# DLRM tower on one core: layers run per tile, a tenth table selected on chip from the third unit on, a ring of 28 gathered rows

### What does this kernel compute?

```python
e  = stack([tbl_t[ids[:, t]] for t in range(26)], axis=1)     # 2048 x 26 x 128
sd = einsum('bfd,bd->bf', e, dense)                           # 26 products
ss = einsum('bfd,bgd->bfg', e, e)                             # 325 pairs are used
h  = concatenate([dense, sd, ss[:, iu, ju], dense], axis=1)   # 2048 x 607
h  = maximum(h @ W_top1 + b_top1, 0)                          # 512
h  = maximum(h @ W_top2 + b_top2, 0)                          # 256
y  = h @ W_top3                                               # 1
```

### Which lines change?

Table 6 is put behind the nine tables on chip: all ten are loaded and split at the start, units 0 and 1 still select nine and gather table 6, units 2 to 7 select ten. A tile then has 17 or 16 gathered rows, in five or four lots. The ring has 28 row blocks. The layers run for each tile alone (128 samples a matmul, where seven units had 256): those of tile T in step T+2, one piece at each of slots 1 to 7; tile 14's in the last slot of step 16 and tile 15's behind it. The second pair of product batches is at slot 2 of the step, where it was at slot 4. The sum of two weight blocks (`w1d`), with its wait for all weights, moves on VectorE from before step 1 to the start of step 2. The order of id loads, stores and loads on the DMA queue is changed to suit, and tables land in nine buffers instead of six.

```diff
-SELECTED = [7, 12, 13, 18, 20, 22, 23, 24, 25]
+CHOICE = [25, 24, 23, 22, 20, 18, 13, 12, 7, 6]
+PER_UNIT = [9, 9] + [10] * 6
+NS = len(CHOICE)
...
-LOT_AT = {0: 0, 2: 1, 3: 2, 5: 3, 6: 4}
+LOT_AT = {4: [0, 2, 4, 6], 5: [0, 2, 3, 5, 6], 6: [0, 1, 3, 4, 6, 7]}
...
-ROWS_RING = 40
+ROWS_RING = 28
...
-    return {0: (0, 1), SLOTS // 2: (2, 3)}.get(m, ())
+    return {0: (0, 1), 2: (2, 3)}.get(m, ())
...
-for _u in range(UNITS - 2):
-    for _p, _at in enumerate([(3, 4), (3, 6), (4, 0), (4, 2), (4, 4), (4, 6), (5, 0)]):
-        PIECE_AT.setdefault((2 * _u + _at[0], _at[1]), []).append((_u, _p))
-
+for _T in range(TILES - 2):
+    for _p in range(PIECES):
+        PIECE_AT.setdefault((_T + 2, _p + 1), []).append((_T, _p))
 for _p in range(PIECES):
-    PIECE_AT.setdefault((TILES, SLOTS - 1), []).append((UNITS - 2, _p))
+    PIECE_AT.setdefault((TILES, SLOTS - 1), []).append((TILES - 2, _p))
...
-        RAWS = 6
-        raws = [eT[:, 2:4, :, :, :].rearrange("p t q i f -> p (t q i f)")[:, k * CELLS * P:(k + 1) * CELLS * P]
-                for k in range(RAWS)]
+        raws = [flat[:, k * CELLS * P:(k + 1) * CELLS * P] for flat, count in (
+                    (eT[:, 2:4, :, :, :].rearrange("p t q i f -> p (t q i f)"), 6),
+                    (gram[:, :, :, :, :].rearrange("p b i g q -> p (b i g q)"), 3)) for k in range(count)]
+        RAWS = len(raws)
...
-                if u >= 2:
-                    sp.wait_ge(layer_ready, PIECES * (u - 2) + L1)
+                if T >= 4:
+                    sp.wait_ge(layer_ready, PIECES * (T - 4) + L1)
...
-                u = (s + 1) // 2
-                if s % 2 == 1 and u < UNITS:
-                    for k in range(3, NS - 1):
-                        load_spread(NS * u + k)
-                elif s % 2 == 0 and u < UNITS:
-                    load_spread(NS * u + NS - 1)
-                    if u + 1 < UNITS:
-                        for k in range(3):
-                            load_spread(NS * (u + 1) + k)
+                u, half = (s + 1) // 2, s % 2 == 0
+                ahead = [] if u >= UNITS else [(u, k) for k in range(3, PER_UNIT[u])] if not half else \
+                    [(u + 1, k) for k in range(3)] if u + 1 < UNITS else []
+                cut = 2 if half else 3
+                for u, k in ahead[:cut]:
+                    load_spread(u, k)
                 store(s - 1)
+                if not half:
+                    for u, k in ahead[cut:-1]:
+                        load_spread(u, k)
                 bring_back(s - 1)
...
+                for u, k in ahead[cut:] if half else ahead[cut:][-1:]:
+                    load_spread(u, k)
...
             for h in range(PARTS_RING):
                 make_part(1, h)
-            dve.wait_ge(w_in, 16 * WEIGHTS)
-            nc.vector.tensor_tensor(w1d[:, :], w1x[:, 0, :], w1x[:, 1, :], ALU.add).then_inc(w1d_ready, 1)
-            dve.wait_ge(w1d_ready, 1)
 
             for s in range(1, TILES + 1):
+                if s == 2:
+                    dve.wait_ge(w_in, 16 * WEIGHTS)
+                    nc.vector.tensor_tensor(w1d[:, :], w1x[:, 0, :], w1x[:, 1, :], ALU.add).then_inc(w1d_ready, 1)
...
-                    nc.tensor.matmul(bank[:, 0:n], w1d[:, p * P:(p + 1) * P],
-                                     xT[:, u % X_RING, first:first + n], start=True, stop=False)
+                    nc.tensor.matmul(bank[:, 0:P], w1d[:, p * P:(p + 1) * P],
+                                     xT[:, u % X_RING, first:first + P], start=True, stop=False)
                     if p == 0:
-                        for T in range(2 * u + first // P, 2 * u + (first + n) // P):
-                            pe.wait_ge(pairs_in[T % 4], 16 * len(LOADS) * (T // 4 + 1))
+                        pe.wait_ge(pairs_in[job % 4], 16 * len(LOADS) * (job // 4 + 1))
...
-            for job in range(UNITS - 1, JOBS):
-                for p in range(PIECES):
-                    layer(job, p)
+            for p in range(PIECES):
+                layer(TILES - 1, p)
```

More of the change, by code:

```diff
@@ L30 @@
 USED = HALF + PAIR * FIELDS
-SELECTED = [7, 12, 13, 18, 20, 22, 23, 24, 25]
-GATHERED = [t for t in range(TABLES) if t not in SELECTED]
-NS, NG = len(SELECTED), len(GATHERED)
+CHOICE = [25, 24, 23, 22, 20, 18, 13, 12, 7, 6]
+PER_UNIT = [9, 9] + [10] * 6
+NS = len(CHOICE)
 SELECTED_ROWS = 1000
@@ L38, with gathered, lots @@
 CP = SELECTED_ROWS // CELLS
[L40 to L44, removed]
+TABLE_OF = [None] + [t for t in range(TABLES) if t not in CHOICE] + CHOICE[::-1]
+def gathered(T):
+    return TABLES - PER_UNIT[T // 2]
+def lots(T):
+    return [list(range(f, min(f + 4, gathered(T) + 1))) for f in range(1, gathered(T) + 1, 4)]
+FIRST_ROW = [sum(gathered(t) for t in range(T)) for T in range(TILES + 1)]
+FIRST_LOT = [sum(len(lots(t)) for t in range(T)) for T in range(TILES + 1)]
+LOT_OF_ROW = [FIRST_LOT[T] + n for T in range(TILES) for n, lot in enumerate(lots(T)) for f in lot]
+NL = max(len(lots(T)) for T in range(TILES))
+FIRST_SPREAD = [sum(PER_UNIT[:u]) for u in range(UNITS + 1)]
 SLOTS = 8
-LOT_AT = {0: 0, 2: 1, 3: 2, 5: 3, 6: 4}
+LOT_AT = {4: [0, 2, 4, 6], 5: [0, 2, 3, 5, 6], 6: [0, 1, 3, 4, 6, 7]}
 PART = 4
-PARTS = NS * CELLS // PART
-UNIT_CELLS = NS * CELLS
+TABLE_PARTS = CELLS // PART
 WINDOW = 2 * SLOTS - 1
-ROWS_RING = 40
+ROWS_RING = 28
 ET_RING = 4
@@ L60, with cells_before, parts_by, lots_at @@
 PIECES = L1 + L2 + 1
-JOBS = UNITS + 1
 SHARED_FROM = 13
[L66 to L73, removed]
+def cells_before(u, w):
+    return min(PER_UNIT[u] * CELLS, PER_UNIT[u] * CELLS * w // WINDOW)
+def parts_by(u, w):
+    return min(PER_UNIT[u] * TABLE_PARTS, cells_before(u, w) // PART + PARTS_RING)
 def window_of(s, m):
     return (s + 1) // 2, m + SLOTS * ((s + 1) % 2)
+def lots_at(s, m):
+    return [n for n, at in enumerate(LOT_AT[len(lots(s))]) if at == m] if s < TILES else []
 def batches_at(m):
-    return {0: (0, 1), SLOTS // 2: (2, 3)}.get(m, ())
+    return {0: (0, 1), 2: (2, 3)}.get(m, ())
 PIECE_AT = {}
-for _u in range(UNITS - 2):
-    for _p, _at in enumerate([(3, 4), (3, 6), (4, 0), (4, 2), (4, 4), (4, 6), (5, 0)]):
-        PIECE_AT.setdefault((2 * _u + _at[0], _at[1]), []).append((_u, _p))
+for _T in range(TILES - 2):
+    for _p in range(PIECES):
+        PIECE_AT.setdefault((_T + 2, _p + 1), []).append((_T, _p))
 for _p in range(PIECES):
-    PIECE_AT.setdefault((TILES, SLOTS - 1), []).append((UNITS - 2, _p))
[L95 to L99, removed]
+    PIECE_AT.setdefault((TILES, SLOTS - 1), []).append((TILES - 2, _p))
 def run_width(f):
@@ L124, in pair_order @@
 def pair_order():
-    field = [0] + [1 + t for t in GATHERED + SELECTED]
+    field = [0] + [1 + t for t in TABLE_OF[1:]]
     order = []
@@ L143, in dlrm_tower @@
     assert N1 == L1 * P and N2 == L2 * P and W_top1.shape[0] == 2 * P + PAIRS
-    assert all(tables[t].shape[0] == SELECTED_ROWS == CP * CELLS for t in SELECTED)
+    assert all(tables[t].shape[0] == SELECTED_ROWS == CP * CELLS for t in CHOICE)
     out_v = out.rearrange("(p t) o -> p (t o)", p=P)
@@ L237, in _, with load_spread @@
         def _(sp):
-            def load_spread(i):
-                u, k = divmod(i, NS)
+            def load_spread(u, k):
+                i = FIRST_SPREAD[u] + k
                 if i >= IDS_RING:
-                    sp.wait_ge(parts_made, 2 * (i - IDS_RING) + 2)
+                    sp.wait_ge(parts_made, TABLE_PARTS * (i - IDS_RING + 1))
                 sp.dma_start(ids_spread[:, i % IDS_RING, :],
@@ L283, in _ @@
             sp.dma_start(ids[:, :, :], ids_cols).then_inc(ids_in, 16)
-            load_spread(0)
+            load_spread(0, 0)
             load_table(0)
-            load_spread(1)
+            load_spread(0, 1)
             load_table(1)
-            load_spread(2)
-            load_spread(3)
+            load_spread(0, 2)
+            load_spread(0, 3)
             load_table(2)
@@ L293, in _ @@
                 load_table(k)
-                load_spread(k + 1)
+                if k + 1 < PER_UNIT[0]:
+                    load_spread(0, k + 1)
             load_x(1)
-            load_spread(NS + 1)
-            load_spread(NS + 2)
+            for k in range(3):
+                load_spread(1, k)
             sp.dma_start(w1x[:, 0, :], W_top1[0:P, :]).then_inc(w_in, 16)
@@ L340, in _ @@
             for T in range(TILES):
-                for n, lot in enumerate(LOTS):
-                    for j in lot:
-                        at = T * NG + j
+                for n, lot in enumerate(lots(T)):
+                    for f in lot:
+                        at = FIRST_ROW[T] + f - 1
                         if at >= ROWS_RING:
-                            old = at - ROWS_RING
-                            pool.wait_ge(lots_turned, NL * (old // NG) + (old % NG) // 4 + 1)
+                            pool.wait_ge(lots_turned, LOT_OF_ROW[at - ROWS_RING] + 1)
                         nc.gpsimd.indirect_dma_start(
```

(93 more changed lines are left out.)

16 lines of the change are left out of this document (8 added, 8 removed).

### What does the profiler show before the change?

One profiled execution on the slowest core, in us unless ns is written; L12 is line 12 of the kernel. 1 busy time (PEld: TensorE's weight loads), 2 busy tenths in 40 slices (PEclk: granted clock), 3 DMA queues, 4 the chain that ended last, 5 costly groups with the idle time before them and its releaser, 6 DMA issues.

```text
span 381.1 us, 9743 instructions
## 1 busy us (share of the span) xinstructions
PE 340.8 (89%) x3976; PEld 313.8 (82%) x3976; DVE 218.4 (57%) x656; ACT 152.6 (40%) x228; POOL 258.0 (68%) x279
## 2 busy tenths in 40 slices
PE   2676759998999999999999999979999999978986
PEld 1665659987999989998999988979999988977776
DVE  0999847673752946565475576373574667312222
ACT  2355334755244544444344533444344623333000
POOL 5777777777777777777777777777777777770000
PEclk9999998999899999999999999998999999988999
DMA  7999784464845655547545654453554853423300
GB/s 182 240 234 215 179 192 101 118 128 85 149 112 105 117 108 118 109 106 108 116 116 108 126 108 117 101 120 79 106 128 97 123 108 82 95 71 54 61 14 1
DMA packets 75921, 44.17 MB, mean 116 GB/s; under 512 B 53298, under 2 KB 69794, under 8 KB 75878
## 3 DMA queue, kind: packets, MB, share of 16 engines
q1 hardware_dynamic: 67174, 25.72, 35.5%
q0 software_dynamic: 8704, 17.84, 18.8%
HBM read 37.78 MB, written 5.76 MB: 114 GB/s over the span
## 4 chain that ended last, share of the span: by engine, by line
PE 63%; DVE 11%; DMA 11%; POOL 6%; issue 4%; SPq 3%; ACT 1%; DVEq 0%
PE chosen_ps L523 13%; PE product L553 12%; PE chosen_ps L525 12%; PE layer_ps L576 10%; DVE onehot L369 7%; PE layer_ps L582 7%; POOL rows L348 6%; PE turned L536 5%; DMA rows<-in_tbl,ids 4%; PE layer_ps L570 3%; DMA b<-in_b_top 3%; DVE table_lo L375 3%; DMA eT<-in_tbl 2%; PE layer_ps L588 1%; DMA gram_dram<-gram 1%
## 5 line engine op out<-in xcount | busy, mean ns | idle before, releaser
L348 POOL DMA_INDIRECT rows<-in_tbl,ids x272 | 257.3, 946 | 84.6 <-issue 74.4
L369 DVE TENSOR_SCALAR onehot<-ids_spread,row_of 128x256 fp32r<-128x256 int32 x576 | 180.3, 384 | 17.2 <-PE chosen_ps L525 9.1
L523 PE MATMUL chosen_ps<-onehot,table_hi 125*128 125x256 f32 x576 | 158.7, 309 | 24.0 <-DVE onehot L369 20.9
L525 PE MATMUL chosen_ps<-onehot,table_lo 125*128 125x256 f32 x576 | 146.7, 288 | 0.0
L523 PEld LDWEIGHTS chosen_ps<-onehot,table_hi 125*128 125x128 f32 x576 | 112.4, 195 | 32.0 <-ACT table_hi L436 13.4
L525 PEld LDWEIGHTS chosen_ps<-onehot,table_lo 125*128 125x128 f32 x576 | 113.1, 196 | 0.3
L449 ACT COPY eT<-turned 128x512 f32<-128x512 f32 (+1 forms) x80 | 51.4, 643 | 68.0 <-PE turned L536 67.3
L478 ACT COPY gram<-product 118x416 f32<-118x416 f32 x58 | 50.5, 917 | 58.4 <-PE product L553 54.0
L459 ACT COPY eT<-chosen_ps 128x256 f32<-128x256 f32 x72 | 46.0, 639 | 50.4 <-PE chosen_ps L525 50.4
L553 PEld LDWEIGHTS product<-eT 128*54 128x54 f32 x2048 | 57.3, 137 | 8.5 <-issue 5.2
L553 PE MATMUL product<-eT 128*54 128x52 f32 x2048 | 61.3, 221 | 2.6 <-ACT eT L467 1.3
(11 more groups left out here) (18 smaller groups left out, 46.5 us busy)
## 6 DMA issues: line engine op xcount, KB each, us to landing
ids_spread<-in_ids_rows SPq DMA_DIRECT2D x72, 128.0 KB, 4.3
gram_dram<-gram SPq DMA_DIRECT2D x64, 87.8 KB
rows<-in_tbl,ids POOLq DMA_INDIRECT x272, 3.3
eT<-in_tbl SPq DMA_DIRECT2D x9, 448.0 KB
pairs<-gram_dram SPq DMA_DIRECT2D x32, 58.5 KB
xT<-in_xT SPq DMA_DIRECT2D x8, 128.0 KB, 4.4
pairs<-gram_dram SPq DMA_DIRECT2D x16, 45.5 KB
w1p<-in_W_top SPq DMA_DIRECT2D x1, 702.0 KB
```

The source lines that it names most:

```text
L348: nc.gpsimd.indirect_dma_start(out=rows[:, at % ROWS_RING, :], out_offset=None, in_=tables[GATHERED[j]], in_offset=bass.IndirectOffsetOnAx ...
L369: made = nc.vector.tensor_scalar(onehot[:, at % PARTS_RING, j, :], ids_spread[:, i % IDS_RING, :], row_of[:, c:c + 1], None, ALU.is_equal)
L523: nc.tensor.matmul(chosen_ps[i % 2][:, 0:UNIT], table_hi[0:CP, k, c, :], hot, start=(c == 0), stop=False)
L525: last = nc.tensor.matmul(chosen_ps[i % 2][:, 0:UNIT], table_lo[0:CP, k, c, :], hot, start=False, stop=(c == CELLS - 1))
```

### What were the times without the change?

| | |
|---|---|
| median of three | 384.68 us |
| the profiled execution | 383.18 us, span 381.1 us |
| mean granted TensorE clock | 0.976 of full speed |
| TensorE busy (PE) | 340.8 us, 89% |
| VectorE busy (DVE) | 218.4 us, 57% |
| ScalarE busy (ACT) | 152.6 us, 40% |
| GpSimd busy (POOL) | 258.0 us, 68% |

### What happened to the run time?

The edit cost 0.87% of the run time.

| | before | after |
|---|---|---|
| median of 15 executions, us | 384.68 | 387.85 |
| lowest to highest, us | 381.66 to 386.5 | 386.0 to 389.68 |
| profiled execution, us | 383.18 | 387.83 |
| its span, us | 381.1 | 386.0 |
| mean granted TensorE clock | 0.976 | 0.991 |

The ratio after to before is 1.0087, with a 95% interval of 1.0062 to 1.0112: 0.9% slower, inside the range of 374 to 391 us, but on the other side of the 384.68 us than the 383 us that were forecast.

What follows compares the result with a forecast made beforehand. TensorE was taken as the limit from step 2 to 14, with GpSimd's gathers almost level, stopping it only at the end. Removed 17 us against 16 us added (18 less some early row waits) gave 383 us, range 374 to 391.

Steps and rivals of the forecast that it cites:

- The selection: Six units select one more table: 48 cells of two matmuls at 0.12 us, 12 us, less 1.6 us for twelve transposes.
- The weight wait: Before step 1 VectorE waits for all weights; moving the weight sum a step later was to save about 8 us.
- Gathers: Twelve fewer end the gathers 15 us earlier, so step 15 no longer waits for the last rows: 5.7 us go.
- the lower clock behind them: Products behind step 15's row wait ran at the lower clock level and the layers after them slowly: about 3 us more saved.
- The ring of 28 rows: It should not bind, since gathers then run ahead of TensorE.
- the start: Preparing the tenth table was to delay it by about 1 us.
- Layers by tiles: Two tiles' layers leave the tail but enter busy steps, which moves work and saves nothing; cost about 3 us in all.
- The 3 us foreseen for half-width matmuls: Layers by tiles: 0.67 us for six half-width matmuls against 1.30 us for full width, about 3 us in all.
- The last pairs: In the tail the last tile's pairs return from DRAM some 11 us after its products, 7 us covered: 4 us of wait.
- the ways to slower: Strongest: fixed layer slots, pairs late in step 2 and at the end, clock drops behind those waits: 391 us; slower 0.26.

### Why was the prediction wrong?

The main cause of the outcome: the tenth table's selection costs 20.7 us, twice the 10.0 us that the twelve dropped gathers give back. Over half of it is the time of the added matmuls on TensorE, nearly all the rest is TensorE waiting for one-hots, and both show in full because after the change TensorE sets the pace of the whole loop. With everything changed but the tenth table the kernel took 376.58 us, with the whole change 387.85 us, and with the seventeenth gather of each tile left out from the third unit on, and nothing selected for it, 367.02 us. The other edits win 7.3 us, and 20.7 - 10.0 - 7.3 is the loss of 3.3 us but for rounding; as all three are differences of the same times, this sum is no check of its own.

**The selection was priced too low; this is the step that failed.** The prediction took 48 cells of two matmuls at 0.12 us, 12 us, less 1.6 us for transposes, and put TensorE's waits for the added one-hots at nothing. Two steps, a pair, take one unit of 256 samples, and steps 3 to 14 are the six pairs of the loop. They grew by 3.6 us each, 21.8 us in all, over those of the kernel with the gather left out. TensorE's selection groups in one pair of steps, in the changed kernel (count, busy us, mean ns, idle time before them):

```profile
L543 PE MATMUL chosen_ps<-onehot,table_hi 125*128 125x256 f32 x80 | 21.2, 300 | 1.0 <-DVE onehot L386 1.0
L545 PE MATMUL chosen_ps<-onehot,table_lo 125*128 125x256 f32 x80 | 19.8, 283 | 0.0
```

In the kernel with nine tables:

```profile
L543 PE MATMUL chosen_ps<-onehot,table_hi 125*128 125x256 f32 x72 | 18.9, 298 | 0.0
L545 PE MATMUL chosen_ps<-onehot,table_lo 125*128 125x256 f32 x72 | 17.8, 283 | 0.0
```

The busy times overlap, so they are not the price. From the start of each to the start of the next matmul, idle time left out, the 160 matmuls take 21.0 us and the 144 take 18.3 us: 2.7 us more a pair, where the prediction had 1.9. The other 1.0 us is the idle time in the first row, which the kernel with nine tables does not have. The waits cost more than this idle time, as TensorE's timeline at one of them shows:

```profile
135.85 0.28 PE L543 MATMUL chosen_ps<-onehot,table_hi 125*128 125x256 f32 x1
135.97 0.28 PE L545 MATMUL chosen_ps<-onehot,table_lo 125*128 125x256 f32 x1
136.80 0.39 PE L543 MATMUL chosen_ps<-onehot,table_hi 125*128 125x256 f32 x1 [0.56 <-DVE onehot L386]
137.02 0.28 PE L545 MATMUL chosen_ps<-onehot,table_lo 125*128 125x256 f32 x1
```

In a run these matmuls start 0.12 us apart. The one before the wait runs for all of its 0.28 us before the engine counts as idle, and the one behind it is followed after 0.22 us: 0.26 us lost beside the 0.56 us. There are three such places in this pair, 0.8 us in all. So the 3.7 us, by which a pair grows where nothing else disturbs it (44.2 us against 40.5 us with the gather left out), are 1.9 us for 16 matmuls at 0.12 us, near what the prediction had, and 1.8 us for waits. Over the six pairs that is 11.5 us for matmuls and some 10 us for waits, which the prediction had at nothing. They are new in the loop; the idle time alone, in steps 3 to 14 of the changed kernel:

```profile
PE chosen_ps L543 <- DVE onehot L386: 5.9, 17, 0.6
```

Where these waits come from can be read at one place. VectorE's timeline in the changed kernel (in brackets what it waited for):

```profile
337.64 0.35 DVE L415 TENSOR_SCALAR h1T<-layer_ps,b 128x128 f32<-128x128 f32 x1 [0.93 <-PE layer_ps L596]
337.91 2.18 DVE L386 TENSOR_SCALAR onehot<-ids_spread,row_of 128x256 fp32r<-128x256 int32 x8
```

The chain of waits at the same place:

```profile
337.91 1.14 DVE onehot L386 x4
339.09 0.39 PE chosen_ps L543
```

VectorE's program has a layer's output ahead of the next one-hots. It stood 0.93 us until TensorE had done that layer's matmuls, wrote `h1T`, and only then began the one-hots; TensorE was through with the older ones before the new ones were there. The three waits of the pair above stand the same way behind layer outputs, which VectorE wrote at 135.3, 143.1 and 160.2 us. VectorE was busy for only 27.7 us of that pair's 44.2 us, so it is not short of time in all. With seven such pieces in every step, and 40 cells a step instead of 36, there is less slack between the two engines; that this is the reason was read from the trace and the order of the program, and a run with the pieces in other slots was not made.

**The weight wait was read from the wrong row, and counted although it could not show.** The prediction took 8 us for the wait of VectorE for all weights ahead of step 1, from the longest wait of TensorE for one-hots. That longest wait lies in the start, as TensorE's waits of the kernel before up to 45 us show:

```profile
PE chosen_ps L523 <- DVE onehot L369: 14.4, 7, 8.0
```

From 45 to 66 us, where the weights are waited for, there is another one:

```profile
PE chosen_ps L523 <- DVE onehot L369: 4.1, 1, 4.1
```

Step 1 became 5.7 us shorter: the 4.1 us, and matmuls that had run at the half clock behind that wait (granted clock 0.50 from 56 to 58 us). But with this edit alone the kernel before took 384.26 us against 384.01: gathers come one each 1.25 us and the last rows land where they did, so waits for rows grew from 6.6 to 14.3 us. In the sum this term and the gain from the gathers were added, though the first is worth nothing as long as the last gathers hold up the end.

**Gathers: right in mechanism, and near in size.** The prediction gave 5.7 us for the rows that step 15 waits for, and about 3 us for the lower clock behind them; leaving out twelve gathers in the kernel with nine tables is worth 10.0 us. The prediction had the layers behind those rows slow too, but only the products were: from 351 to 355 us, in the layers, the kernel before was granted the full clock. The ring of 28 rows did not bind: GpSimd waits for transposes 4.0 us in all in the changed kernel, in pieces of 0.3 us, as long as the gap between any two gathers. And the start is not later for a tenth table, where 1 us was foreseen: step 1 begins at 44.6 us with it, and at 45.2 us in the kernel before.

**Layers by tiles: they save more than nothing.** The prediction said that moving two tiles' layers out of the tail into busy steps saves nothing. With nine tables, the layers by tiles and the edits that go with them took the kernel from 384.0 to 376.6 us, 7.3 us. The last rows land at 346 us with them and at 345 us before, and what follows the start of step 16 shrinks from 35.2 to 25.9 us, as TensorE does that work where it would have waited for rows. With ten tables, layers by units took 382.54 us, layers by tiles 387.85 us: 4.8 us the other way. There the stretch from step 16 on wins 7.0 us, but steps 2 and 15 grow by 6.7 and 5.0 us, since the layers in them are plain work where no row is waited for. The 3 us foreseen for half-width matmuls do not show in the length of a pair, 40.7 us with nine tables by tiles and 41.2 us before. The matmuls of the layers do take longer, from start to start 11.8 us a pair against 10.9 us, but selection and transposes around them take some 1.3 us less.

**The last pairs: term right, too small.** The wait of 4 us for the last tile's pairs was measured at 3.0 us, and what hangs on it came to 6.5 us: with that wait taken away the changed kernel took 381.02 us. The clock falls to half (granted clock 0.51 from 374.2 to 379.4 us, the 5 us behind the wait), and six matmuls take 1.28 us instead of 0.67. The prediction had this only among the ways to slower. The Trainium skill, "TensorE: Matmul & The Clock Gate", section "HAM oscillation — how this bites in real kernels", tells of groups of matmuls that each wait for a DMA and so run at the lower clock again; this trace agrees, with the 1.28 us behind the wait and 0.67 us where there is none.

The prediction's own sum, 384.68 - 17 + 16, comes to 383.7 us rather than 383 us.

What stays open: no run tells whether pieces in other slots, or one-hots made further ahead, would take the waits away. Nor is the gain of 7.3 us split between the layers by tiles and the smaller edits, but for the weight sum, which is worth nothing alone.

### What carries over to other kernels?

Where two engines run level, relief of one and load on the other must not be priced as separate terms: find which engine stops the loop after the change, and take the whole difference from that one. Here the layers by tiles win 7.3 us and the tenth table with layers by units wins 1.4 us, each with the smaller edits, but both together lose 3.3 us, because each uses up the same idle time of TensorE.

A matmul added to a full TensorE can cost more than its slot, when its operands come from an engine that also waits for TensorE: 16 matmuls more in a pair of steps cost 3.6 us, or 0.23 us each where a slot is 0.12 us. A wait also costs more than the idle time that the profile prints, 0.26 us more each time here, since the last matmul before it runs out with nothing behind it. And the longest wait of a row belongs to a place; ask for the waits of the stretch before it is used as a term.

### What did the runs show of the hardware?

A wait of 3.0 us of TensorE for a DMA was followed by about 5 us at the half clock. With the wait removed the kernel took 6.5 us less, of which the traces show 3.0 us as the wait and 2.6 us as the slower layer behind it, and the mean granted clock of the execution was 0.999. Selection matmuls that start 0.12 us apart in a run lose 0.26 us beside the idle time where one of them waits. In the kernel before, the granted clock dips in five of the 40 slices, and its mean is 0.976; in the changed kernel, which has hardly any idle time in its loop, TensorE kept the full clock from step 1 to the last tile.
